# The high powers of R in fp32 and behind L's first transposes; L's low part on VectorE

### Which function is being tuned?

```python
h = relu(layernorm(x)); x0 = h                 # x: 16 x 512 x 128
h = x0 @ fc_w.T + fc_b
alph = sigmoid(alpha)[:, None]
w_eff = w * clip(d, 0, 1) @ w.T
for _ in range(8):                             # dt = 1/8
    f = alph * 0.5 * (adj @ h - h) + h @ w_eff - h + x0
    h = h + dt * f
return x + h
```

### What does the change do?

R^5 to R^8, FR and G are made by one fp32 matmul each (no split of R, fc_w and the bias square). TensorE transposes L's first column block ahead of R^5 to R^8 and does the first high products of L squared before the transposes of the second block. VectorE makes L's first row (ScalarE before) and the low part of L (GpSimd before); its order is changed, with four terms of C moved ahead. Z of batch 0 gets a PSUM bank of its own and no longer waits for L2T_lo. The first warm-up has 25 matmuls (20) and the first two fills 5 (4).

```diff
-WARM_UP = 20
-FILL_R = (4, 4, 8)
+WARM_UP = 25
+FILL_R = (5, 5, 8)
...
-        ps_g = [ps_tp[0], ps_st[1]]
+        ps_g = [ps_tp[0], ps_acc[1]]
+        ps_z = [ps_st[0], ps_acc[0]]
...
-            for k in range(T):
-                pool.wait_ge(L_hi_set, k + 1)
-                nc.gpsimd.tensor_tensor(L_lo[:, k], L[:, k], L_hi[:, k].bitcast(F32), ALU.subtract).then_inc(L_lo_set, 1)
-
-            pool.wait_ge(F_hi_set, 1)
-            nc.gpsimd.tensor_tensor(F_lo[:], fc_sb, F_hi[:].bitcast(F32), ALU.subtract).then_inc(F_lo_set, 1)
-
...
-            def r_high(n):
-                act.wait_ge(R_set, 3 + n)
-                four = slice(1 + 4 * n, 5 + 4 * n)
-                nc.scalar.activation(R_hi[:, four, :], R[:, four, :], ACT.Copy).then_inc(R_hi_set, 1)
...
             def l_high(k):
                 act.wait_ge(L_dve_set, k + 1)
-                if k < T - 1:
-                    act.wait_ge(L_row_set, k + 1)
-                elif k:
-                    act.wait_ge(L_col_set, k)
+                if k == 0:
+                    act.wait_ge(L_row0_set, 1)
+                if k == T - 1:
+                    act.wait_ge(L_col_set, T - 1)
+                if 0 < k < T - 1:
+                    act.wait_ge(L_row_set, k)
                 nc.scalar.activation(L_hi[:, k], L[:, k], ACT.Copy, accum_out=u_col[:, k:k + 1]).then_inc(L_hi_set, 1)
...
-            r_high(0)
             l_column(0)
-            l_row(0)
+            lt_high(0)
             l_high(0)
-            lt_high(0)
...
-            def high_powers_of_r():
-
-                pe.wait_ge(R_lo_set, 1)
-                product(ps_tp[1][:], (R_hi[:, 4, :], R_lo[:, 4, :]), (R_hi[:, 1:5, :], R_lo[:, 1:5, :]), True,
-                        True).then_inc(R_done, 1)
-
             def fr(n):
 
                 if n:
                     pe.wait_ge(R_set, 4)
                 else:
+                    pe.wait_ge(mats_in, 16)
                     pe.wait_ge(G_set, 1)
-                pe.wait_ge(F_lo_set, 1)
-                pe.wait_ge(R_lo_set, n + 1)
-                four = slice(1 + 4 * n, 5 + 4 * n)
-                product(ps_fr[n][:], (F_hi[:], F_lo[:]), (R_hi[:, four, :], R_lo[:, four, :]), True, True).then_inc(FR_done, 1)
+                nc.tensor.matmul(ps_fr[n][:], fc_sb, R[:, 1 + 4 * n:5 + 4 * n, :], start=True, stop=True).then_inc(FR_done, 1)
 
             def transpose_l(k):
...
                 pe.wait_ge(x0_lo_set, b + 1)
-                pe.wait_ge(L2T_lo_set, b + 1)
+                if b:
+                    pe.wait_ge(L2T_lo_set, 1)
+                else:
+                    pe.wait_ge(x0T_set, 1)
                 for m in range(T):
-                    ins = product(ps_acc[b][:], (x0_hi[:, b, m, :], x0_lo[:, b, m, :]), (LT_hi[:, m, :], LT_lo[:, m, :]),
+                    ins = product(ps_z[b][:], (x0_hi[:, b, m, :], x0_lo[:, b, m, :]), (LT_hi[:, m, :], LT_lo[:, m, :]),
...
             def make_g(n):
 
                 if n:
-                    pe.wait_ge(x0T_set, NB)
-                pe.wait_ge(b_lo_set, 1)
-                pe.wait_ge(R_lo_set, n + 1)
-                four = slice(1 + 4 * n, 5 + 4 * n)
-                product(ps_g[n][:], (b_square_hi[:], b_square_lo[:]), (R_hi[:, four, :], R_lo[:, four, :]), True,
-                        True).then_inc(G_done, 1)
+                    pe.wait_ge(R_set, 4)
+                    pe.wait_ge(L2T_lo_set, 2)
+                pe.wait_ge(b_square_set, 1)
...
-                        if m == 0 and s == 0 and n == 3:
-                            pe.wait_ge(G_set, 2)
+                        if m == 0 and s == 0 and n == 2:
+                            pe.wait_ge(Z_lo_set, 1)
+                        elif m == 0 and s == 0 and n == 3:
...
-            high_powers_of_r()
             transpose_l(0)
+            powers_of_r(3, 4, 1, 4)
             make_g(0)
+            l2_high_part(0)
             transpose_l(1)
-            l2_high_part(0)
...
+            def first_row_of_l():
+
+                dve.wait_ge(row_in, 16)
+                nc.vector.tensor_scalar(L[:, 0, 1:T, :], adj_sb[:, T:2 * T - 1, :], gate[:, 0:1], None,
+                                        ALU.mult).then_inc(L_row0_set, 1)
+
+            def l_low(k):
+                dve.wait_ge(L_hi_set, k + 1)
+                lo_part(L_lo[:, k], L[:, k], L_hi[:, k]).then_inc(L_lo_set, 1)
...
-            nc.vector.tensor_scalar(exp_alpha[:], exp_alpha[:], 1.0, None, ALU.add).then_inc(gate_chain, 1)
+            nc.vector.tensor_scalar(exp_alpha[:], exp_alpha[:], 1.0, 2.0 / DT, ALU.add, ALU.mult).then_inc(gate_chain, 1)
...
-            nc.vector.tensor_scalar(gate[:], gate[:], DT * 0.5, None, ALU.mult).then_inc(gate_chain, 1)
-            dve.wait_ge(gate_chain, 3)
...
             powers_of_r(2, 2, 2)
-            dve.wait_ge(b_hi_set, 1)
-            nc.vector.scalar_tensor_tensor(b_square_lo[:], ones_square[:], b_col, b_square_hi[:].bitcast(F32), ALU.mult,
-                                           ALU.subtract).then_inc(b_lo_set, 1)
+            dve.wait_ge(gate_set, 1)
+            make_l(0)
+            powers_of_r(3, 3, 4)
+            first_row_of_l()
             dve.wait_ge(dt_ident_set, 1)
             dve.wait_ge(R_set, 2)
-            add_c(in_turn(r_terms(0, 2), r_terms(1, 1), r_terms(2, 1)))
-            powers_of_r(3, 3, 4)
-            r_low(0)
-            dve.wait_ge(gate_set, 1)
-            make_l(0)
+            add_c(in_turn(r_terms(0, 2), r_terms(1, 1)))
             make_l(1)
             lt_low(0)
+            l_low(0)
             make_l(2)
+            statistics(0)
+            lt_low(1)
+            l_low(1)
             make_l(3)
-            lt_low(1)
-            statistics(0)
             statistics(1).then_inc(ln_chain, 1)
-            r_low(1)
+            add_c(r_terms(3, 4))
             lt_low(2)
+            l_low(2)
...
             lt_low(3)
+            l_low(3)
             normalize(0)
...
-            add_c(in_turn(r_terms(6, 7), r_terms(4, 7), r_terms(2, 2)[1:]))
+            add_c(in_turn(r_terms(6, 7), r_terms(4, 7), r_terms(2, 2)))
...
-            add_c(in_turn(r_terms(2, 7)[2:], r_terms(0, 7)[2:]))
+            add_c(in_turn(r_terms(2, 7)[2:], r_terms(0, 7)[2:])[:4])
+            z_low(0)
+            add_c(in_turn(r_terms(2, 7)[2:], r_terms(0, 7)[2:])[4:])
             c_whole(0)
-            z_low(0)
-            add_c(in_turn(r_terms(1, 7)[1:], r_terms(3, 7), r_terms(5, 7)))
+            add_c(in_turn(r_terms(1, 7)[1:], r_terms(5, 7)))
             c_whole(1)
             z_low(1)
 
```

More of the change, by code:

```diff
@@ L96, in build @@
         R = sb("R", [P, STEPS + 1, P])
-        R_hi, R_lo = pair("R", [P, STEPS + 1, P])
-        F_hi, F_lo = pair("F", [P, P])
         C = sb("C", [P, 2, GIANT, P])
         C_hi, C_lo = pair("C", [P, 2, GIANT, P])
-        ones_square = sb("ones_square", [P, P])
-        b_square_hi, b_square_lo = pair("b_square", [P, P])
+        ones_square, b_square = sb("ones_square", [P, P]), sb("b_square", [P, P])
         G = sb("G", [P, 2, GIANT, P])
@@ L139, in build @@
             sem(n) for n in ("ones_set", "warm_set", "zeros_set", "ident_set", "dt_ident_set"))
-        exp_set, gate_chain, gate_set, diag_set, L_dve_set, L_col_set, L_row_set = (
-            sem(n) for n in ("exp_set", "gate_chain", "gate_set", "diag_set", "L_dve_set", "L_col_set", "L_row_set"))
+        exp_set, gate_chain, gate_set, diag_set, L_dve_set, L_row0_set, L_col_set, L_row_set = (
+            sem(n) for n in ("exp_set", "gate_chain", "gate_set", "diag_set", "L_dve_set", "L_row0_set", "L_col_set", "L_row_set"))
         L_hi_set, L_lo_set, LT_done, LT_hi_set, LT_lo_set = (
@@ L144, in build @@
         L2T_done, L2T_hi_set, L2T_lo_set = sem("L2T_done"), sem("L2T_hi_set"), sem("L2T_lo_set")
-        d_set, wTd_set, R_done, R_set, R_hi_set, R_lo_set, F_hi_set, F_lo_set, FR_done, FR_used = (
-            sem(n) for n in ("d_set", "wTd_set", "R_done", "R_set", "R_hi_set", "R_lo_set", "F_hi_set", "F_lo_set",
-                             "FR_done", "FR_used"))
+        d_set, wTd_set, R_done, R_set, FR_done, FR_used = (
+            sem(n) for n in ("d_set", "wTd_set", "R_done", "R_set", "FR_done", "FR_used"))
         C_chain, C_set, C_hi_set, C_even_lo_set, C_odd_lo_set = (
             sem(n) for n in ("C_chain", "C_set", "C_hi_set", "C_even_lo_set", "C_odd_lo_set"))
-        ones_square_set, b_hi_set, b_lo_set, G_done, G_set, B_set = (
-            sem(n) for n in ("ones_square_set", "b_hi_set", "b_lo_set", "G_done", "G_set", "B_set"))
+        ones_square_set, b_square_set, G_done, G_set, B_set = (
+            sem(n) for n in ("ones_square_set", "b_square_set", "G_done", "G_set", "B_set"))
         ln_chain, std_set, normed_set, x0_hi_set, x0_lo_set = (
@@ L235, in l_row @@
                 at = shell_start[s] + T - s
-                if s == 0:
-                    act.wait_ge(row_in, 16)
                 nc.scalar.activation(L[:, s, s + 1:T, :], adj_sb[:, at:at + T - 1 - s, :], ACT.Copy,
```

(53 more changed lines are left out.)

### What did one profiled run look like?

One profiled execution on the slowest core, in us unless ns is written; L12 is line 12 of the kernel. 1 busy time (PEld: TensorE's weight loads), 2 busy tenths in 40 slices (PEclk: granted clock), 3 DMA queues, 4 the chain that ended last, 5 costly groups with the idle time before them and its releaser, 6 DMA issues.

```text
span 74.1 us, 1143 instructions; the slowest of 8 cores (71.4 to 74.1 us)
## 1 busy us (share of the span) xinstructions
PE 67.2 (91%) x409; PEld 58.6 (79%) x409; DVE 52.7 (71%) x148; ACT 27.4 (37%) x64; POOL 12.8 (17%) x21
## 2 busy tenths in 40 slices
PE   4779679999999996699999999999999999999950
PEld 4657458778888875588889998888899999999940
DVE  1087480699979997999999999858976492492350
ACT  6190563999330548474660300202202260260000
POOL 5134006157900000000033000403412000000000
PEclk9999999999999999999999999999999999999999
DMA  0969930000000000000000000000000000000043
GB/s 7 132 191 262 302 99 0 0 0 9 0 0 4 0 0 4 0 0 0 0 0 0 9 0 0 0 0 0 0 0 0 0 0 9 0 0 0 0 163 121
DMA packets 2021, 2.43 MB, mean 33 GB/s; under 512 B 224, under 2 KB 1504, under 8 KB 2016
## 3 DMA queue, kind: packets, MB, share of 16 engines
q1 hardware_dynamic: 2016, 2.36, 12.3%
HBM read 1.84 MB, written 0.52 MB: 32 GB/s over the span
## 4 chain that ended last, share of the span: by engine, by line
PE 62%; DVE 17%; ACT 11%; DMA 4%; issue 2%; ACTq 0%
PE ps_acc L339 10%; PE ps_acc L341 10%; PE ps_acc L340 10%; PE ps_tp L339 6%; PE ps_tp L341 6%; PE ps_tp L340 6%; DMA cols<-columns 4%; PE ps_st L341 3%; PE ps_st L339 3%; PE ps_st L340 3%; DVE R_lo L528 3%; DVE normed L567 3%; PE ps_tp L350 3%; DVE C L637 2%; ACT L_hi L247 2%; DVE x0T_lo L531 2%
## 5 line engine op out<-in xcount | busy, mean ns | idle before, releaser
L280 ACT ACTIVATE S_hi<-S 128x256 fp32r<-128x256 f32 x12 | 5.0, 418 | 19.5 <-DVE S L613 19.5
L341 PE MATMUL ps_acc<-S_hi,L2T_lo 128*128 128x256 f32 x32 | 9.0, 280 | 0.0
L339 PE MATMUL ps_acc<-S_hi,L2T_hi 128*128 128x256 f32 x32 | 8.9, 279 | 0.0
L340 PE MATMUL ps_acc<-S_lo,L2T_hi 128*128 128x256 f32 x32 | 8.9, 279 | 0.0
L528 DVE TENSOR_TENSOR S_lo<-S,S_hi 128x256 fp32r<-128x256 f32 (+1 forms) x14 | 7.0, 508 | 0.3
L637 DVE SCALAR_TENSOR_TENSOR C<-R,C 128x128 f32<-128x128 f32 x25 | 6.8, 328 | 0.1
L199 POOL TENSOR_TENSOR L_lo<-L,L_hi 128x512 fp32r<-128x512 f32 x4 | 5.3, 1313 | 8.2 <-ACT L_hi L247 8.2
L340 PEld LDWEIGHTS ps_acc<-S_lo,L2T_hi 128*128 128x128 f32 x32 | 6.0, 188 | 0.0
L339 PEld LDWEIGHTS ps_acc<-S_hi,L2T_hi 128*128 128x128 f32 x32 | 6.0, 187 | 0.0
L341 PEld LDWEIGHTS ps_acc<-S_hi,L2T_lo 128*128 128x128 f32 x32 | 6.0, 188 | 0.0
L345 PE MATMUL ps_acc<-warm 128*128 128x128 bf16 x36 | 4.6, 313 | 1.0 <-DVE warm L655 1.0
(11 more groups left out here) (160 smaller groups left out, 176.5 us busy)
## 6 DMA issues: line engine op xcount, KB each, us to landing
xs<-x_rows SPq DMA_DIRECT2D x2, 256.0 KB, 6.1
out<-y SPq DMA_DIRECT2D x4, 128.0 KB, 1.7
adj_sb<-adj_shell SPq DMA_DIRECT2D x1, 320.0 KB, 6.1
adj_sb<-adj_column SPq DMA_DIRECT2D x1, 256.0 KB, 4.1
adj_sb<-adj_row SPq DMA_DIRECT2D x1, 192.0 KB, 4.8
adj_sb<-adj_shell SPq DMA_DIRECT2D x1, 192.0 KB, 6.0
mats<-matrices SPq DMA_DIRECT2D x1, 128.0 KB, 6.0
cols<-columns SPq DMA_DIRECT2D x1, 67.0 KB, 2.9
```

The lines of the kernel that those rows point to most:

```text
L280: nc.scalar.activation(S_hi[(s + 1) % 2][:, t], S[:, t], ACT.Copy).then_inc(S_hi_set, 1)
L339: nc.tensor.matmul(o, a[0], b[0], start=start, stop=False)
L340: nc.tensor.matmul(o, a[0], b[1], start=False, stop=False)
L341: return nc.tensor.matmul(o, a[1], b[0], start=False, stop=stop)
```

### What were the times without the change?

| | us |
|---|---|
| time, median of 3 (75.25 to 75.6) | 75.5 |
| the profiled execution's own time | 75.87 |
| its span on the slowest core | 74.1 |
| TensorE busy (PE) | 67.2 (91%) |
| VectorE busy (DVE) | 52.7 (71%) |
| ScalarE busy (ACT) | 27.4 (37%) |
| GpSimd busy (POOL) | 12.8 (17%) |

### What happened to the run time?

New time over old: 0.9646, so faster.

The changed kernel takes 72.77 us (median of 4 runs, 72.65 to 72.84) against 75.44 us before: a ratio of 0.9646, 95% interval 0.9619 to 0.9672, so 2.67 us less. The profiled execution took 72.65 us, its span on the slowest core 70.9 us.

What follows compares the result with a forecast made beforehand. TensorE was taken as the bound, almost unbroken from 9.80 us. Z 0.6 us sooner, the second G product 0.15 back and the normalisation 1.2 sooner made about 1.6 us: 73.9 us, range 72.5 to 75.4.

Steps and rivals of the forecast that it cites:

- the work ahead of the normalisation: Upstream of the normalisation on VectorE: it starts 0 to 2 us sooner, counted as 1.2 us.
- the open point: Early TensorE: whether the longer fill closes the gap at 9 us and brings 2.4 GHz earlier; normalisation 0 to 2 us sooner.
- the way to the other side: Clock at 1.2 GHz until 13 us, later second transposes, L_lo delaying the normalisation over 1 us: 75.9 us; chance of slower 0.11.
- The way in which the longer fill was to help: Early TensorE: the longer fill might close the gap at 9 us and bring the 2.4 GHz level earlier.
- The conversion of R: Ahead of L's first transposes: waits of 0.70 us for R_hi and 0.69 for R_lo no longer hold them up.
- the new place of L's first transposes: Early TensorE: L's first transposes no longer stand behind R's conversion and its products.
- The estimate of 0.15 us more for each product: TensorE: five fp32 products replacing split ones add about 0.15 us each at 2.4 GHz, 0.75 in all.
- The forecast's slow case: Early TensorE at 1.2 GHz until 13 us: two early fp32 products cost about 0.4 us more each.
- Z ahead of L2T_lo: TensorE, first Z product: starts right behind first_s(1) without the 0.62 us wait, 0.6 us sooner.
- The low part of L on VectorE: VectorE gains L_lo four times at 0.69 us each; most of the added work should fall into idle time.
- One for one: TensorE from 31.43 us to the end has no real gap; bringing that stretch forward comes off the time in full.

### Why was the prediction right, and what it sized too small?

The forecast was 73.9 us, in a range of 72.5 to 75.4, and faster; measured were 72.77 us against 75.44. Direction and range held. The gain was forecast at 1.6 us and was 2.67 us, and two terms of the sum were too small: the work ahead of the normalisation, counted as 1.2 us, and Z, counted as 0.6 us.

**Main cause.** The kernel is timed by its slowest core, and before the change that was a core whose TensorE was late at 2.4 GHz or had lost it. In the profiled execution before, a core at 2.4 GHz by 5.3 us had a span of 71.4 us, one with the same work still at 1.2 GHz at 12 us had 73.2 us. After the change all eight cores of the profiled execution are at 2.4 GHz by about 7 us and have spans of 70.2 to 70.9 us, and in the other three executions no span is over 71.0 us. The changed kernel with only the old fill took 73.98 us, so the seven matmuls of fill that the change adds (20 to 25 ahead, 4 to 5 twice) are worth 1.2 us of the 2.67. The old kernel with ten matmuls added in its idle time at 8 us and nothing else took 74.35 instead of 75.33 us. This is the largest single term, shown by runs of both kernels, but it is under half of the gain: two changes of the schedule, the wait ahead of Z and the conversion of R, are worth 0.9 and 0.66 us beside it. Part of the profiled difference is not the clock: the slowest core before, with a span of 74.1 us, had also received its first columns 1.0 us late. And a late core is not excluded by the new fill: the changed kernel with Z in its old bank had one core at 73.4 us in one of four executions, the others at 71.1 to 71.9 us; it was not traced.

**The clock, in the prediction.** It was named as the open point (normalisation 0 to 2 us sooner, counted as 1.2) and as the way to the other side (1.2 GHz until 13 us, 75.9 us). That rival occurred on no core of the changed kernel's profiled execution. What was wrong is the size: from the slowest core before to the slowest core after the normalisation came 3.1 us sooner (22.52 to 19.45), outside the span I gave it. About 1.0 us of that was the late arrival of the first columns on that one core; against a core that was early at 2.4 GHz it came only 0.4 us sooner (19.85 to 19.45). Taken back alone, the fill and the conversion of R, both ahead of the normalisation, cost 1.2 and 0.66 us in the kernel's time, 1.9 together against the 1.2 counted. The way in which the longer fill was to help was half wrong: it was to close the idle time at 8 to 9 us, and in the old kernel with the new fill alone 1.55 to 1.74 us of it stayed, in five of six executions one to five cores had a mean granted clock of 0.977 (the traced one of them was back at 1.2 GHz behind that idle time), and the time was 74.9 us. What closes it is that the product no longer waits for the conversion. I took the slowest core's trace as the kernel's; its neighbours, with the same instructions and spans of 71.4 to 73.2 us, already showed how much hung on the clock.

The Trainium skill, page "TensorE: Matmul & The Clock Gate", Part 1, says that the rise to 2.4 GHz comes at another matmul from run to run of the same kernel. This case agrees, and shows it from core to core: it came between about 4.4 and 13 us on the eight cores of one execution before the change. The same section puts the cost of the slow start below 1% of a typical span; here the fill that shortens it was worth 1.2 us of 73.98, 1.6%, and the measurement decides.

**The conversion of R.** That R^5 to R^8 stood behind ScalarE's and VectorE's conversion was right. With those powers split again in the changed kernel TensorE waited 1.01 us ahead of them and the time was 73.43 us, 0.66 us more. The forecast also gave the new place of L's first transposes a part in this; in that run they stood first as well, and they did not hide the conversion.

**fp32 products.** The estimate of 0.15 us more for each product at 2.4 GHz held: the two products FR (powers of R with fc_w) take 1.72 us (18.88 to 20.60) against 1.38 before (22.94 to 24.32), 0.17 each, and the second G product 0.86 against 0.69. The forecast's slow case, the early fp32 products at 1.2 GHz, occurred on no core of the profiled execution.

**Z ahead of L2T_lo.** Forecast as 0.6 us from the idle time in the trace; with the old bank and wait put back the time was 73.64 us, 0.9 us more. The mechanism was right and the term too small, as a wait also costs the overlap of neighbouring matmuls (0.94 us from start to start against 0.70 of idle time).

**The low part of L on VectorE.** Forecast as work that mostly falls into idle time. With it back on GpSimd the kernel took 72.75 us, the same. The move is neutral, for a reason that the prediction did not give: VectorE pays 2.4 us for it, and is spared a stretching of its own instructions by about as much (three terms of C took 3.03 us beside GpSimd, 0.94 us alone). R_lo at 1.37 instead of 0.69 us, in the trace before, was the sign of it.

**One for one.** The forecast held that whatever brings the last stretch forward comes off the time in full. On the latest core the first of the four steps began at 37.79 us before and at 34.57 us after, 3.2 us sooner, and the longest span went from 74.1 to 70.9 us. From the last product to the end of the span it is 2.8 to 3.0 us on most cores of either kernel, but up to 3.4 us on some (3.37 on the core with the longest span after), so that core, whose steps began 0.5 us earlier than the latest one's, ended no sooner. What lengthens that end, in which the result is written out, was not tested.

The single steps taken back give 1.21 (fill), 0.66 (conversion), 0.87 (Z) and nothing (low part of L), 2.74 in all against 2.67 measured. They are nearly additive. What the transposes' new place, the moved terms of C, L's first row on VectorE and fp32 for FR and G bring was not tried by itself.

### What carries over to other kernels?

Before a prediction for a kernel on eight cores, compare the spans and the length of one and the same matmul on all cores; where they differ with equal instructions, the slowest core is late by its clock or by its first transfer, and the length of the same matmul tells which. Where it is the clock, fill matmuls at the start and in idle stretches of 1 to 2 us are the cheapest thing to try: ten of them, on which no work depends, took 1.0 us off this kernel. And a wait in front of a matmul cost the overlap with the matmul before on top of the idle time that the trace shows, 0.94 us for 0.70.

### What did the runs show of the hardware?

- The mean granted clock tells of a fall but not of a late rise. A core that stayed at 1.2 GHz to 12 us is shown with 1.000; one that fell back behind idle time is shown with 0.976 or 0.977. The late rise is read from durations only (four transposes in 1.05 us against 0.60).
- In the kernel before with the new fill, a core at 2.4 GHz that then waited 1.74 us for VectorE was at 1.2 GHz from about 9.5 us (it had resumed at 8.91) to about 12.9 us. Two other cores of that execution waited the same 1.74 us and stayed at 2.4 GHz.
- Three VectorE instructions with both tensors in SBUF took 3.03 us beside GpSimd's subtraction (two SBUF inputs), 0.94 us without it, while LT_lo, with one input in PSUM, took 0.69 us beside GpSimd and alone. The Trainium skill, page "SBUF — State Buffer", section "Who interferes with whom", says that a VectorE instruction with two SBUF inputs contends with a GpSimd one that reads SBUF, and one with at most one SBUF input does not, outside the two-port modes; these rows agree.
